# Four-batch column-tiled router logits, fp32 sorted rows, and a later place for the list blocks

**Profile.** One profiled execution on the slowest core, in us unless ns is written; L12 is line 12 of the kernel. 1 busy time (PEld: TensorE's weight loads), 2 busy tenths in 40 slices (PEclk: granted clock), 3 DMA queues, 4 the chain that ended last, 5 costly groups with the idle time before them and its releaser, 6 DMA issues.

```text
span 540.2 us, 13739 instructions
## 1 busy us (share of the span) xinstructions
PE 517.8 (96%) x4974; PEld 461.4 (85%) x4974; DVE 254.2 (47%) x523; ACT 248.5 (46%) x462; POOL 253.5 (47%) x237
## 2 busy tenths in 40 slices
PE   8999798999999999999999999999999999999990
PEld 7987676999889999999999999999999998888880
DVE  5849864444443444444544354444444544333330
ACT  4956464444443444453544444444444444444430
POOL 3999033233344453534353545454434544454633
PEclk9999799999999999999999999999999999999996
DMA  9794669899977777888989888988777676455663
GB/s 288 264 343 135 207 228 246 229 260 242 243 125 176 191 200 178 193 195 201 205 201 168 191 185 214 196 185 182 191 181 189 135 139 116 71 78 90 76 71 60
DMA packets 95136, 98.10 MB, mean 182 GB/s; under 512 B 43600, under 2 KB 74192, under 8 KB 94992
## 3 DMA queue, kind: packets, MB, share of 16 engines
q1 hardware_dynamic: 77088, 70.01, 49.6%
q0 software_dynamic: 17984, 27.18, 29.5%
HBM read 69.99 MB, written 22.45 MB: 171 GB/s over the span
## 4 chain that ended last, share of the span: by engine, by line
PE 77%; DMA 10%; DVE 5%; issue 4%; POOL 2%; SPq 1%; POOLq 0%; ACT 0%; DVEq 0%
PE bank L724 26%; PE bank L749 9%; PE bank L750 9%; PE bank L751 9%; PE bank L643 6%; DMA out<-y,list 5%; PE bank L706 5%; DMA out<-attn_rows 4%; PE bank L646 3%; PE bank L582 3%; PE bank L595 3%; PE bank L655 2%; DMA xT_split<-x_sorted 2%; PE bank L573 1%; PE bank L697 1%
## 5 line engine op out<-in xcount | busy, mean ns | idle before, releaser
L411 POOL DMA_INDIRECT out<-y,list x68 | 111.0, 1632 | 184.8 <-DMA out<-attn_rows 89.3
L724 PE MATMUL bank<-xT_split,w1s 128*128 128x256 bf16 x1632 | 184.4, 273 | 2.4 <-DMA xT_split<-x_sorted 2.4
L724 PEld LDWEIGHTS bank<-xT_split,w1s 128*128 x1632 | 159.1, 98 | 21.3 <-issue 2.8
L548 ACT ACTIVATE gelu<-bank 128x512 f32<-128x512 f32 x136 | 81.2, 597 | 173.3 <-PE bank L724 171.8
L749 PE MATMUL bank<-w2s,gelu_hi 128*128 x544 | 148.2, 272 | 0.0
L751 PE MATMUL bank<-w2s,gelu_lo 128*128 x544 | 148.3, 273 | 0.0
L750 PE MATMUL bank<-w2s,gelu_hi 128*128 x544 | 148.3, 273 | 0.0
L987 DVE TENSOR_TENSOR gelu_lo<-gelu,gelu_hi 128x512 bf16<-128x512 f32 x136 | 94.1, 694 | 99.0 <-ACT gelu_hi L549 96.9
L390 POOL DMA_INDIRECT x_sorted<-xn_table,list x72 | 77.3, 1073 | 52.2 <-issue 26.4
L549 ACT ACTIVATE gelu_hi<-bank 128x512 bf16<-128x512 f32 x136 | 80.5, 592 | 0.0
L1004 DVE TENSOR_SCALAR y<-bank,gate 128x256 f32<-128x256 f32 x68 | 31.3, 481 | 74.5 <-DMA out<-y,list 51.0
(11 more groups left out here) (124 smaller groups left out, 482.8 us busy)
## 6 DMA issues: line engine op xcount, KB each, us to landing
toeplitz<-z_reversed SPq DMA_DIRECT2D x32, 1024.0 KB, 7.5
w_stage<-w1T SPq DMA_DIRECT2D x16, 512.0 KB, 4.3
w_stage<-w2T SPq DMA_DIRECT2D x16, 512.0 KB, 5.2
x_normed<-x SPq DMA_DIRECT2D x8, 512.0 KB, 7.3
xn_table<-x_halves SPq DMA_DIRECT2D x8, 512.0 KB, 4.4
out<-attn_rows POOLq DMA_DIRECT2D x16, 256.0 KB
x_sorted<-xn_table,list POOLq DMA_INDIRECT x72, 5.4
xT_split<-x_sorted SPq DMA_TRANSPOSE x72
```

The lines of the kernel that those rows point to most:

```text
L411: nc.gpsimd.indirect_dma_start(out=out[:, :], out_offset=bass.IndirectOffsetOnAxis(ap=idt[:, 2 * n + m:2 * n + m + 1], axis=0), in_=y[:, m ...
L548: nc.scalar.activation(act[:, q % 2, :], ps_h[q][:, :], ACT.Gelu)
L724: ins = nc.tensor.matmul(o, w1s[:, e, wl, k, c * P:(c + 1) * P], xT[:, n % 2, xl, k, :], start=(k == 0 and wl + xl == 0), stop=(k == KD - ...
```

**Old kernel.**

| what | value |
|---|---|
| time, median of 3 (lowest to highest) | 542.06 us (541.96 to 544.56) |
| the profiled execution: its own time, its span | 542.03 us, 540.2 us |
| busy share of the span: PE, DVE, ACT, POOL | 96%, 47%, 46%, 47% |
| busy in the stretch 15 to 20 us, 5 us long: PE, DVE, ACT, POOL | 5.00, 3.91, 5.00, 4.60 us |
| the same, 20 to 25 us | 4.99, 3.89, 5.00, 4.75 us |
| the same, 30 to 35 us | 5.00, 0.69, 2.25, 4.68 us |
| PE busy, and its mean granted clock as a share of full, 160 to 400 us | 240.00 of 240 us, 1.00 |
| the same, 520 to 540.2 us | 7.00 of 20.20 us, 0.77 |

**Reference program.**

```python
# attention: 16 heads of 16, mixing weights from one softmax over the sequence
z = softmax(einsum('bse,he->bsh', xn, W_A) * SCALING, axis=1)
roll[b,h,i,j] = z[b,(i - j) % S,h] if j <= i else 0
attn = einsum('bhij,bjhd->bihd', roll, xn @ W_V.T).reshape(B,S,E) @ W_O.T + b_O
# experts: 8, the best 2 for each token, hidden size 1024
probs = softmax(xn @ router_w.T);  vals, idx = top_k(probs, 2)
for e in range(8):
    w = sum(where(idx == e, vals, 0), axis=-1)
    ffn += w[:, None] * (gelu(xn @ w1[e].T) @ w2[e].T)
```

**Modification.** The logits of a group are computed with the 32-column matrix as the stationary operand and the turned rows as the moving one: the four batches write four blocks of 32 partitions of one bank, which are read out by ScalarE and turned back by TensorE for the router. The softmax over the sequence reads the banks as they are, so its own turning is gone. GpSimd normalises two tiles of every four, ScalarE the other two. The DRAM table holds fp32 rows; the gathered rows are split into bf16 halves in the main loop, by ScalarE and VectorE. Tiles 0 and 1 are turned by TensorE, the others by DMA as before. VectorE copies 2 of the 16 turned pairs (before: 4). The list blocks follow V pairs 9 to 12 instead of 8 to 11. Rows are gathered three tiles ahead. `y` waits for an earlier addition than before, the attention's rows are added after the tile's own rows, and the waits for landed additions in the conditional tiles stand behind the last of them.

```diff
-ROW = 2 * D + 2 * NE
+ROW = D + NE
...
-        xh = [sb(f"x_halves{i}", [P, NT // 2, 2, D], BF16, [at]) for i, at in enumerate((w1_at, w2_at))]
+        xs1 = sb("x_sorted1", [P, 2, ROW], F32, [w2_at + 6 * EXP])
...
-        xs = sb("x_sorted", [P, 2, 2, ROW], U16, zone)
+        xs = sb("x_sorted", [P, 2, ROW], F32, zone)
+        xh = sb("x_halves", [P, 2, 2, D], BF16, zone)
...
-            if i % 4 == 3:
-                eng.wait_ge(evac_dve, i // 4 + 1)
+            if i % 8 == 7:
+                eng.wait_ge(evac_dve, i // 8 + 1)
             else:
-                eng.wait_ge(evac_act, i - i // 4 + 1)
...
+        def rows_of(n):
+            return xs1 if n == 1 else xs
+        def rows_wait(eng, n):
+            eng.wait_ge(*((g1_in, 32) if n == 1 else (g_in, 32 * max(n, 1))))
+        def added_in(u):
+            return next(n for n in range(MAYBE) if u // 2 * 2 + 1 in proj_at(n))
         def out_place(u):
...
+                    if landed is not None:
...
                     units(n)
+                    if landed is not None:
+                        nest.callback(landed, n)
+            if landed is not None:
+                landed(MAYBE - 1)
...
-                sp.wait_ge(hl_done, B * (g + 1))
-                k = B * (g % (NJ // 2))
-                sp.dma_start(xn_g[g, :, :, 0:2 * D], xh[2 * g // NJ][:, k:k + B].rearrange("p t l d -> p t (l d)").bitcast(U16)).then_inc(xn_out, 16)
-            sp.dma_start(xn_dram[TOK:TOK + PADROWS, :], zeros.bitcast(U16)).then_inc(pads_out, 16)
+                sp.wait_ge(xn_done, 2 * (g + 1))
+                sp.wait_ge(xnp_done, 2 * (g + 1))
+                sp.dma_start(xn_g[g, :, :, 0:D], xw[:, B * g:B * (g + 1), :]).then_inc(xn_out, 16)
+            sp.dma_start(xn_dram[TOK:TOK + PADROWS, :], zeros).then_inc(pads_out, 16)
             sp.dma_start(out[TOK:TOK + PADROWS, :], zeros[:, 0:D]).then_inc(pads_out, 16)
...
-                sp.wait_ge(g_in[n % 2], 32 * (n // 2) + 32)
-                if n > 1:
-                    sp.wait_ge(g1_done, 4 * (n - 1))
+                sp.wait_ge(xlo_done, n + 1)
+                sp.wait_ge(g1_done, 4 * (n - 1))
                 for m in range(2):
                     sp.dma_start(xT[:, n % 2, :, :, m * P:(m + 1) * P].rearrange("p l k n -> p (l k) n"),
-                                 xs[:, n % 2, m, 0:2 * D].bitcast(BF16), transpose=True).then_inc(xT_in[n % 2], 16)
+                                 xh[:, m].rearrange("p l d -> p (l d)"), transpose=True).then_inc(xT_in[n % 2], 16)
                 if n >= MAYBE:
-                    sp.wait_ge(xT_in[n % 2], 32 * (n // 2) + 32)
+                    sp.wait_ge(xT_in[n % 2], 32 * (n // 2))
...
-            def halves(t):
-                half = xh[2 * t // NT][:, t % (NT // 2)]
-                pool.wait_ge(xn_done, t + 1)
-                nc.gpsimd.tensor_copy(half[:, 0, :], xw[:, t, :]).then_inc(hl_hi, 1)
-                pool.wait_ge(hl_hi, t + 1)
-                nc.gpsimd.tensor_tensor(half[:, 1, :], xw[:, t, :], half[:, 0, :],
-                                        ALU.subtract).then_inc(hl_done, 1)
-            for t in range(NT):
-                halves(t)
-                if t in (3 * B - 1, 4 * B - 1):
-                    pool.wait_ge(x_in[NJ - 1], 16)
-                    for q in range(2 * (t // B) - 4, 2 * (t // B) - 2):
-                        nc.gpsimd.dma_start(out_b[q], x_cp[q]).then_inc(x_out, 16)
+            def norm(t):
+                nc.gpsimd.tensor_scalar(xw[:, t, :], xw[:, t, :], rstd[:, t:t + 1], nmr[:, t:t + 1], ALU.mult,
+                                        ALU.add).then_inc(xnp_done, 1)
+            for g in range(NJ):
+                pool.wait_ge(coef_done, g + 1)
+                for t in range(B * g + 2, B * (g + 1)):
+                    norm(t)
+                if g % 2 == 1:
+                    pool.wait_ge(x_in[g], 16)
+                    nc.gpsimd.dma_start(out_b[g // 2], x_cp[g // 2]).then_inc(x_out, 16)
...
-                        out=xs[:, n % 2, m, :], out_offset=None, in_=xn_dram[:, :],
+                        out=rows_of(n)[:, m, :], out_offset=None, in_=xn_dram[:, :],
                         in_offset=bass.IndirectOffsetOnAxis(ap=idt[:, 2 * n + m:2 * n + m + 1], axis=0),
-                    ).then_inc(g_in[n % 2], 16)
+                    ).then_inc(g1_in if n == 1 else g_in, 16)
+            def next_rows(n):
+                if n == 2:
+                    pool.wait_ge(gate_done, 1)
+                    pool.wait_ge(xtp_done, 1)
+                else:
+                    pool.wait_ge(gate_done, n)
+                    pool.wait_ge(xlo_done, n)
+                gather(n)
             def tile(n, convs, projs):
-                ahead = acc_before(n)
-                if n + 2 < NTILE:
-                    pool.wait_ge(gate_done, n + 1)
-                    pool.wait_ge(xT_in[n % 2], 32 * (n // 2) + 32)
-                    gather(n + 2)
-                if projs and projs[-1][1] % 2 == 1:
-                    add_rows(*projs[-1], ahead)
-                    ahead = ahead + 1
+                if n + 3 < NTILE:
+                    next_rows(n + 3)
                 for m in range(2):
                     pool.wait_ge(y_done, 2 * n + m + 1)
                     if n == 0:
                         pool.wait_ge(x_out, 16 * B)
                     if m == 0 and n > 0:
-                        pool.wait_ge(acc_out, 16 * ahead)
+                        pool.wait_ge(acc_out, 16 * acc_before(n))
                     nc.gpsimd.indirect_dma_start(
                         out=out[:, :], out_offset=bass.IndirectOffsetOnAxis(
                             ap=idt[:, 2 * n + m:2 * n + m + 1], axis=0),
                         in_=y[:, m, :], in_offset=None, compute_op=ALU.add,
                     ).then_inc(acc_out, 16)
...
-                if n >= MAYBE - 1:
-                    pool.wait_ge(acc_out, 16 * acc_before(n + 1))
-            def add_rows(b, j, ahead):
+                if projs and projs[-1][1] % 2 == 1:
+                    add_rows(n, *projs[-1])
+            def landed(n):
+                pool.wait_ge(acc_out, 16 * acc_before(n + 1))
+                if n + 3 < NTILE:
+                    pool.wait_ge(g_in, 32 * (n + 3))
+            def add_rows(n, b, j):
                 pool.wait_ge(at_done, NJ * b + j + 1)
-                pool.wait_ge(acc_out, 16 * ahead)
...
+            next_rows(2)
...
+            def logits_out(h):
+                a.wait_ge(lg_done, NJ // 2 * (h + 1))
+                nc.scalar.activation(ez[:, h * S // 2:(h + 1) * S // 2], psz[:, h, :], ACT.Copy).then_inc(lgT_done, 1)
...
+            def x_hi(n):
+                if n < 2:
+                    a.wait_ge(xtp_done, n + 1)
+                    nc.scalar.activation(xT[:, n, 0].rearrange("p k n -> p (k n)"), ps_x[:, :],
+                                         ACT.Copy).then_inc(xhi_done, 1)
+                else:
+                    rows_wait(a, n)
+                    if n > 2:
+                        a.wait_ge(xT_in[(n - 1) % 2], 32 * ((n - 1) // 2))
+                    nc.scalar.activation(xh[:, :, 0, :], xs[:, :, 0:D], ACT.Copy).then_inc(xhi_done, 1)
...
-                for t in range(B * g, B * (g + 1)):
+                for t in range(B * g, B * g + 2):
                     norm(t)
                 if g + 1 < NJ:
                     std_of(g + 1)
                 if g >= 1:
                     turned_in(2 * g - 2)
                     turned_in(2 * g - 1)
-                if g == 6:
-                    a.wait_ge(lg_done, NT // 2)
+                if g == 5:
+                    logits_out(0)
+                if g == 7:
+                    a.wait_ge(lgt_done, 1)
                     nc.scalar.activation(lgz[:, 0:NT // 2, :].rearrange("p t n -> p (t n)"), ps_lg[0][:, :],
                                          ACT.Copy).then_inc(lgA_done, 1)
             turned_in(NPAIR - 2)
             turned_in(NPAIR - 1)
+            logits_out(1)
...
+                if n == 0:
+                    x_hi(1)
                 if projs:
                     turned(*projs[0])
                 if convs:
                     evacuate(NJ * convs[-1][0] + convs[-1][1])
                 if len(projs) == 2:
                     turned(*projs[1])
+                if n + 2 < NTILE:
...
-                pe.wait_ge(xn_done, 2 * i + 2)
+                if i % 2 == 0:
+                    pe.wait_ge(xn_done, i + 2)
+                else:
+                    pe.wait_ge(xnp_done, i + 1)
...
-            def logits(i):
-                evac_wait(pe, i)
-                for t in (2 * i, 2 * i + 1):
-                    to = ps_lg[t // (NT // 2)][:, t % (NT // 2) * NP:(t % (NT // 2) + 1) * NP]
-                    for k in range(KD):
-                        ins = nc.tensor.matmul(to, xnT[:, i, (2 * (t % 2) + k) * P:(2 * (t % 2) + k + 1) * P],
-                                               wcat[:, k, :], start=(k == 0), stop=(k == KD - 1),
```

(154 more changed lines are left out.)

2 lines of the change are left out of this document (removed).

**Outcome.**

| | before | after |
|---|---|---|
| time, median of 6 (lowest to highest) | 543.31 us (541.57 to 546.04) | 527.47 us (526.96 to 527.72) |
| profiled execution: its time, its span | 542.03 us, 540.2 us | 526.96 us, 525.1 us |
| busy share: PE, DVE, ACT, POOL | 96%, 47%, 46%, 47% | 96%, 51%, 49%, 45% |

What follows compares the result with a forecast made beforehand. Besides TensorE's steady main loop, the opening up to the last logits and the tail behind the last matmul bound the kernel; 4.5 + 1.5 + 1.5 + 4 = 11.5 us, less 1 us, gave 531.5 us, range 526.5 to 537.5 us.

Steps and rivals of the forecast that it cites:

- both limits: Opening: TensorE's logits cost 15.3 us; with them cut, ScalarE, busy from 15 to 25 us, becomes the limit.
- VectorE would set the pace almost equally: Opening: once ScalarE loses 9.5 us of scalings and gains about 2.4 us, VectorE limits nearly as much.
- The logits' cost: Opening: column tiling lets four batches share TensorE's array, cutting the logits' 15.3 us to a quarter to a half.
- Routing starts about 4.5 us earlier, and all behind it follows: Opening: last logits near 29 us, 1.3 us more for read-out, turning back and copy; later work shifts by about 4.5 us.
- The list blocks: Middle: a V pair fills most of TensorE's 2.9 us wait for the one-hots, minus 1.5 us.
- Tiles 0 and 1 turned on TensorE: Middle: removes the 2.4 us wait for transposed rows and adds about 0.9 us of turning, minus 1.5 us.
- The main loop: Steady tiles: TensorE full, work unchanged; splitting adds about 1.3 us per tile to half-idle engines; no change.
- The rival of 548 us: Main loop: late gathers hold up the Gelus 0.5 us in 34 tiles, 17 us; slower 0.07.
- The tail: Last tile: without y's 3.04 us landing wait and a needless gather, last scatter begins near 528 us, minus 4 us.
- The small waits: Whole kernel: 1 us taken off the summed gain for new small waits.

**Why the prediction was right, and which of its steps missed.**

The forecast was 531.5 us with a range of 526.5 to 537.5 us; the kernel took 527.47 us instead of 543.31 us, ratio 0.9705 (0.9679 to 0.973). The direction and the range held, but the sum of 10.5 us was a third too small, and that the time still lies in the range, 1 us above its lower end, is in part luck: it holds a gain of 2.56 us that no term had named.

**The main cause.** Half of the gain lies in the opening, up to the products from which the sorted list is made: the first routing step starts 5.03 us earlier, and the routing behind it takes 2.56 us less. The first of these needed two parts of the change at once. The first routing step started at 30.11 us instead of 35.14 us. With all normalisation put back on ScalarE it started at 35.94 us and the kernel took 532.94 us; with the logits put back in their old form it started at 34.17 us and the kernel took 531.36 us. The first left ScalarE full and TensorE idle for a third to a half of the time, the second left TensorE full and ScalarE not. The prediction had named both limits, ScalarE's behind TensorE's, and gave 4.5 us; 5.0 us were measured. It put the last logits near 29 us and the steps from there to routing at 1.3 us, which is 4.8 us by its own figures; they ended at 28.75 us, and the steps took 1.36 us. That VectorE would set the pace almost equally doesn't show: from 20 to 25 us it was busy for 3.01 us and ScalarE for 4.89 us.

**The logits' cost.** A quarter to a half of 15.3 us was expected; 5.2 us were measured, a third. The Trainium skill, "TensorEngine Tiling (Array Packing)", section Overview, gives up to 4 times for a dimension of 32 or less. The trace agrees with that as a bound: 15.3 to 5.2 us is a factor of 2.9, though the two forms differ in which operand moves.

**The step that missed: "Routing starts about 4.5 us earlier, and all behind it follows".** It did more than follow: the routing itself became 2.56 us shorter, from 21.04 to 18.48 us between its first copy and the first one-hot product. The prediction left out that GpSimd's splitting of rows, 36.6 us of work that before ran on to 48.2 us, stood beside it. With 14 pairs of such operations on scratch tiles put back on GpSimd, the stretch was 21.38 us and the time 529.94 us; single VectorE instructions went from 424 to 714 ns and from 426 to 777 ns (573 and 776 ns before the change). The Trainium skill, "SBUF — State Buffer", section Who interferes with whom, says that a VectorE instruction with two SBUF inputs contends with a GpSimd instruction that reads SBUF. The trace agrees for these: both have two inputs in SBUF, while the reductions beside them, with one, took 421 and 420 ns instead of 419 and 420.

**The list blocks.** These are four groups of matmuls that sort the tokens; TensorE had stood idle for 2.85 us ahead of the first, waiting for VectorE's one-hots. The term was 1.5 us: the blocks come one V pair (the matmuls that make the values of two row tiles) later, and that pair fills the wait. With the blocks put back one pair, the idle time was 2.06 us, the V pair behind it took 3.44 us instead of 1.96 at a granted clock that fell to 0.50, and tile 0 started 1.51 us later, 1.23 us of it beyond the shift of the opening (528.36 us in all). So the move is worth 1.2 us ahead of tile 0, near the term, but the prediction had left the lower clock out. From the first one-hots to the last list block it took 11.63 us before, 9.89 us after and 10.45 us with the blocks put back: the other 1.2 us of that stretch went with the lower clock, which before the change lasted longer (3.76 us for the V pair, 1.25 us instead of 0.80 for the second block). No run isolates why.

**Tiles 0 and 1 turned on TensorE.** The term was 1.5 us: waits of 2.4 us for DMA transposes go, 0.9 us of turning come. Tile 1 started 2.14 us closer to tile 0, since its wait of 2.24 us for the transposes is gone. Ahead of tile 0 nothing was gained: tile 0 came 0.68 us closer to the last list block (12.66 instead of 13.34 us), but with the list blocks put back, and both tiles still turned on TensorE, it was 13.33 us, so those 0.7 us belong to the list blocks. A new wait of 1.76 us for the gathered rows stands there. That is 2.1 us, by the traces alone; no run isolated it.

**The main loop.** No change was forecast, and from tile 1 to the last tile it took 422.01 us instead of 421.97 us: the splits on ScalarE and VectorE fitted beside TensorE. The rival of 548 us, gathers that hold up the Gelus, did not occur.

**The tail.** The term was 4 us, 2.99 us were measured: the last scatter started 13.17 us after the last tile's first matmul instead of 15.61. The prediction wanted both of two things out of the way, a wait of `y` for a landing and an unneeded gather, and only the first went: `y` lost its wait of 3.04 us, but the gather still stands ahead of the last scatters, 512.74 to 515.33 us. Putting back the waits for landed additions changed nothing that can be told from noise (528.03 us, last scatter 13.24 us after the tile's start), so they were not the cause. With the gather moved behind the scatters the kernel took 528.62 us: its late landing held VectorE ahead of `y`, the last scatter started after 12.63 us, and two gathers then stood behind it, so that the end came 23.06 instead of 21.02 us after the tile's start. Which of the other edits gave the 3 us is not isolated.

**The small waits**, 1 us taken off for safety: TensorE's new waits are the 1.76 us for the gathered rows and 0.96 us ahead of the third list block. Both lie in stretches that became shorter all the same.

**What to carry to other kernels.**

Where two engines are both nearly full in a stretch, relieve both before judging either: here each half alone left the opening within 1 us of its old length. When an engine off the path loses work, look at what runs beside it, since GpSimd's elementwise work was stretching a serial chain on VectorE. And look at the granted clock behind an idle time of TensorE before pricing it by its length: here the V pair behind two such waits took 1.5 to 1.8 us more than at the full clock, and behind another wait of about the same length nothing was lost.

**What the runs showed of the hardware that was not expected.**

- VectorE and GpSimd lengthen each other: 128x256 instructions of VectorE took 714 and 777 ns beside GpSimd's work and 424 and 426 ns without, and GpSimd's subtractions up to 0.93 us beside them and 0.67 us without.
- TensorE's granted clock fell to 0.50 ahead of the V pair behind the first list block, in the two kernels in which TensorE had stood idle there for 2.85 and 2.06 us; the fp32 matmuls of that pair took 3.76 and 3.44 us instead of about 2.0. The length of the idle time doesn't decide it: a wait of 2.24 us ahead of tile 1 before the change, and one of 2.02 us ahead of tile 0 in the kernel with the gather moved, left the clock at 1.00.
- Column-tiled fp32 matmuls (128x32 stationary, 128 columns moving) went through at 5.2 us for 128 records with a mean of 278 ns each, so on average about seven of them overlap in the trace, whose ends of matmuls are modelled; before it was 15.3 us for 128 records, about two.
